# Ten 512-column products into a spare PSUM bank, ahead of every routing step's rank products

## The chip, the cores and the metric

The kernel runs on one core of a Trainium2 chip. Its time is the device time of one execution in microseconds (us), and lower is better. The engines are named as the profile names them: PE is TensorE (PEld its weight loads), DVE is VectorE, ACT is ScalarE, POOL is GpSimd and SP is SyncE.

## The reference, cut to what matters

50,000 rows of 256 numbers pass through a sparse message step over 25,000 edges and then through a feed-forward layer of eight experts. The router sends each row to one expert, an expert takes only a limited number of rows, and the rows beyond that limit pass unchanged.

```python
x = x + gnn(_layernorm(x), src, dst, edge_weight)       # segment sum of weighted neighbours
h = _layernorm(x)
logits = h @ gate_w + gate_b                            # 50000 x 8
idx = argmax(softmax(logits)); prb = its probability
one_hot = jax.nn.one_hot(idx, 8)
pos = (jnp.cumsum(one_hot, axis=0) * one_hot).sum(-1) - 1   # place in the expert's queue
kept = pos < C                                          # C = ceil(1.25 * 50000 / 8)
ybuf = relu(buf @ w1 + b1) @ w2 + b2                    # per expert, buf = the rows it took
x = x + nan_to_num(ybuf[idx, min(pos, C - 1)] * (prb * kept))
```

## The kernel before, in words

The program has three parts, one behind the other: the edge stage (25 steps), the routing stage (`route_tokens`, 49 steps of 1024 rows) and the experts stage. Each engine has its own stream of instructions in which nothing is reordered, and semaphores written by hand join the streams. The change touches PE's stream in the routing stage alone.

In the edge stage, PE makes 64 fp16 products of 256 columns in every step (`ps_sum`, L377), back to back, and then waits for the next step's masks. This stage matters here only because it shows what PE's clock does around such a burst.

In the routing stage step `s` goes through the engines in this way.

- SP loads the rows (`xt`) and the edge sums (`at`), and stores the sum to `out_x`.
- DVE adds them into `pay` (L662). `pay` has four buffers, so this add waits until the scatter of step s-4 has landed (`sent`). Behind the add, DVE first finishes an older step: `slot(s-2)` waits for PE's ranks of step s-2 (`ranked`), reads them (`place`, L734) and makes the row addresses `slot_i` (L749). Then come the statistics of step s (L668, L677) and the normalising factors (`t_shift`, L690), and last `choice(s-1)`: it waits for the logits of step s-1 (`gated`) and makes the one-hot choice `hot` (L724).
- ACT normalises the rows into `h` (L571), two of the eight groups at a time, and copies PE's transposes out of PSUM (`hT`, L567).
- PE (`body`) transposes `h` in four banks of four transposes (L620). Behind the second bank it makes the rank products of the step before (`rank(s-1)`: nine short products, L589 and L591), and behind each later bank the gate products of an earlier one (L605, 8 columns each, 32 instructions in a step). The last gate product raises `gated`.
- POOL scatters the step's rows to the experts' queues, with eight indirect DMAs (L540), as soon as `slot_i` is there.

So PE's ranks of one step stand on the way to the next one: the rank products feed `slot`, DVE makes the next step's statistics behind `slot`, ACT makes `h` from these, and PE's next transposes, with the next ranks behind them, need `h`.

Of the kernel before, what the change touches and what calls it, by code (L numbers as in the profile page):

```python
# [24 lines left out]
F32 = mybir.dt.float32  # L25
# [5 lines left out]
P = 128  # L31
# [29 lines left out]
def steps(eng, total, unroll, body):  # L61


    for r in range(unroll):
        body(0, r)
    with eng.Fori(1, total // unroll) as i:
        for r in range(unroll):
            body(i, r)
    for r in range(total % unroll):
        body(total // unroll, r)  # L70


def edge_and_constants(nc, ctx, t):
# [67 lines left out]
    BANKS = G * D // 512  # L141
    PER_BANK = G // BANKS
    turn = lambda i, r: (HOLD // INPUTS) * i + r // INPUTS
# [5 lines left out]
    with nc.Block() as block:  # L149
# [96 lines left out]
        def _(act):  # L246
# [16 lines left out]
            def copy_sums(i, r):  # L263
# [4 lines left out]
                for b in range(BANKS):  # L268
                    act.wait_ge(summed, BANKS * s + b + 1)
                    part = slice(b * PER_BANK, (b + 1) * PER_BANK)  # L270
                    act.activation(sums[:, r, part, :], ps_sum[:, part, :], ACT.Copy).then_inc(sums_out, 1)
# [83 lines left out]
        def _(pe):  # L355
            def body(i, r):
# [14 lines left out]
                for k in range(BANKS):  # L371

                    if not (isinstance(i, int) and s == 0):
                        pe.wait_ge(sums_out, BANKS * (s - 1) + k + 1)
                    for c in range(k * PER_BANK, (k + 1) * PER_BANK):
                        for b in range(G):
# [6 lines left out]
def route_tokens(nc, ctx, t):  # L383
# [52 lines left out]
    ones, before, ident, eps = t["ones"], t["before"], t["ident"], t["eps"]  # L436

    ps_T = ctx.enter_context(nc.psum_tensor("ps_T", [P, G * KD, P], F32))
    ps_L = ctx.enter_context(nc.psum_tensor("ps_L", [P, 512], F32))
    ps_R = ctx.enter_context(nc.psum_tensor("ps_R", [P, 512], F32))  # L440
    logits = ps_L[:, 0:G * E].rearrange("p (g e) -> p g e", g=G)
    ranks = ps_R[:, 0:(G + 1) * E].rearrange("p (g e) -> p g e", g=G + 1)

# [33 lines left out]

    BANKS = G * KD * P // 512
    PER_BANK = G * KD // BANKS

    with nc.Block() as block:

        @block.sync
        def _(sp):
            sp.dma_start(gw[:], gate_w.rearrange("(k p) e -> p k e", p=P)).then_inc(consts, 16)
            sp.dma_start(gb[:], gate_b.partition_broadcast(P)).then_inc(consts, 16)

            def load(i, r):
                s = RING * i + r

                if not (isinstance(i, int) and s < 2):
                    sp.wait_ge(x1_ready, s - 1)
                b = base_of(i, r)
                sp.dma_start(xt[:, r % 2], x[bass.ds(b, STEP), :].rearrange("(g p) d -> p g d", p=P))\
                    .then_inc(loaded[r % 2], 16)
                sp.dma_start(at[:, r % 2], agg[bass.ds(b, STEP), :].rearrange("(g p) d -> p g d", p=P))\
                    .then_inc(loaded[r % 2], 16)

            def store(i, r, b):
                sp.wait_ge(x1_ready, RING * i + r + 1)  # L500
                sp.dma_start(out[bass.ds(b, STEP), :].rearrange("(g p) d -> p g d", p=P), pay[:, r, :, 0:D])\
                    .then_inc(out_written[r], 16)

            load(0, 0)
            for r in range(1, RING):
                load(0, r)
                store(0, r - 1, base_of(0, r - 1))
            with sp.Fori(1, S // RING) as i:
                for r in range(RING):
                    load(i, r)  # L510
                    if r:
                        store(i, r - 1, base_of(i, r - 1))
                    else:
                        store(i - 1, RING - 1, base_of(i - 1, RING - 1))
            n = S // RING
            load(n, 0)
            store(n - 1, RING - 1, base_of(n - 1, RING - 1))

            sp.wait_ge(out_written[RING - 1], 16 * n)
            store(n, 0, base_of(n, 0))  # L520
            for r in range(RING):
                sp.wait_ge(out_written[r], 16 * (n + (r == 0)))
# [26 lines left out]
        def _(act):  # L549
            def body(i, r):  # L550
# [10 lines left out]
                def copy(k):  # L561
# [3 lines left out]
                    act.wait_ge(turned, BANKS * s + k + 1)  # L565
                    part = slice(k * PER_BANK, (k + 1) * PER_BANK)
                    act.activation(hT[:, part, :], ps_T[:, part, :], ACT.Copy).then_inc(hT_ready, 1)  # L567
# [11 lines left out]
        @block.tensor  # L579
        def _(pe):  # L580
            def rank(i, r):

                s = RING * i + r
                q = r % 2

                pe.wait_ge(hot_ready, s + 1)
                if not (isinstance(i, int) and s < 1):
                    pe.wait_ge(slot_ready, s)
                pe.matmul(ranks[:, 0:G, :], before[:], hot[:, q], start=True, stop=False, skip_group_check=True)  # L589
                for g in range(G):  # L590
                    last = pe.matmul(ranks[:, g + 1:G + 1, :], ones[:],  # L591
                                     hot[:, q, g, :].unsqueeze(1).broadcast_to([P, G - g, E]),
                                     start=False, stop=(g == G - 1), skip_group_check=True)
                last.then_inc(ranked, 1)

            def gate(s, k, i):
                pe.wait_ge(hT_ready, BANKS * s + k + 1)

                if not (isinstance(i, int) and isinstance(s, int) and s < 1):
                    pe.wait_ge(hot_ready, s)  # L600
                else:
                    pe.wait_ge(consts, 32)
                for g in range(k * G // BANKS, (k + 1) * G // BANKS):
                    for kd in range(KD):
                        last = pe.matmul(logits[:, g, :], hT[:, g * KD + kd, :], gw[:, kd, :],  # L605
                                         start=(kd == 0), stop=(kd == KD - 1))
                if k == BANKS - 1:
                    last.then_inc(gated, 1)

            def body(i, r):  # L610
                s = RING * i + r
                q = r % 2
                for k in range(BANKS):
                    pe.wait_ge(h_ready, BANKS * s + k + 1)

                    if not (isinstance(i, int) and s < 1):
                        pe.wait_ge(hT_ready, BANKS * (s - 1) + k + 1)
                    for n in range(k * PER_BANK, (k + 1) * PER_BANK):
                        g, kd = divmod(n, KD)
                        last = pe.transpose(ps_T[:, n, :], h[:, q, g, kd * P:(kd + 1) * P], ident[:])  # L620
                    last.then_inc(turned, 1)
                    if k == 1 and not (isinstance(i, int) and s < 1):
                        rank(*((i, r - 1) if r else (i - 1, RING - 1)))
                    if k:
                        gate(s, k - 1, i)
                gate(s, BANKS - 1, i)
            steps(pe, S, RING, body)
            rank(LAST // RING, 0)

        @block.vector  # L630
# [559 lines left out]
def build_program(nc, x, src, dst, edge_weight, gate_w, gate_b, w1, b1, w2, b2, out):  # L1190
# [12 lines left out]
    with ExitStack() as outer:  # L1203
        t["ident"] = outer.enter_context(nc.sbuf_tensor("ident", [P, P], F32))
        t["before"] = outer.enter_context(nc.sbuf_tensor("before", [P, P], F16))
        t["ones"] = outer.enter_context(nc.sbuf_tensor("ones", [P, P], F16))
        t["eps"] = outer.enter_context(nc.sbuf_tensor("eps", [P, 1], F32))
        for name, n in (("first_unit", E + 1), ("first_row", E), ("first_blank", E),
                        ("half_unit", E), ("half_row", E)):
            t[name] = outer.enter_context(nc.sbuf_tensor(name, [1, n], I32))  # L1210
        WF = w1.shape[1] * w1.shape[2] // P
        t["raw"] = outer.enter_context(nc.sbuf_tensor("raw", [P, 2 * WF], F32))
        with ExitStack() as ctx:
            edge_and_constants(nc, ctx, t)

        t["whi"] = outer.enter_context(nc.sbuf_tensor("whi", [P, 2, 2 * WF], F32R))
        t["wlo"] = outer.enter_context(nc.sbuf_tensor("wlo", [P, 2, 2 * WF], F32R))
        for phase in (route_tokens, run_experts):
            with ExitStack() as ctx:
                phase(nc, ctx, t)  # L1220
# [22 lines left out]
```

## Time and profile before

| what | value |
|---|---|
| median of three runs | 3410.81 us (3410.78 to 3413.04) |
| the profiled execution, and its span | 3410.61 us, 3408.9 us |
| mean granted PE clock in the span | 0.834 |
| PE, DVE, ACT, POOL busy | 83%, 66%, 45%, 52% |
| routing stage: first transposes to last scatter issue | 695.5 to 1296.6 us |

The profiled execution is 0.2 us from the median, so its stages can be read as those of the median. A granted clock of 1.00 is 2.4 GHz, one of 0.50 is 1.2 GHz. A busy share is that of one engine over the whole span; the three stages have different limits, so the routing stage is read by itself.

### The profile page before, as it was taken

To read this page: it belongs to the slowest core of one execution; us is meant where nothing else is said; L and a number is where in the kernel's file an instruction comes from. 1 tells how busy PE (TensorE), PEld (TensorE's weight loads), DVE (VectorE), ACT (ScalarE), POOL (GpSimd) and SP (SyncE) were. 2 spreads that over 40 slices of the span, in tenths; PEclk is the share of its full clock that TensorE was granted. 3 is DMA by queue.
4 is the path that set the end of the run, shared out by engine and by line. 5 is a ranking of instruction groups with operands and counts; after the bars stand their busy time and mean duration, and the time that the engine had idled before them with its cause. 6 is when DMAs were issued, how large, how long until landed. Compare 5 with 4: busy or idle time off the path is not lost.

```text
span 3408.9 us, 59978 instructions
## 1 busy us (share of the span) xinstructions
PE 2827.2 (83%) x18806; PEld 2602.6 (76%) x18807; DVE 2246.2 (66%) x5836; ACT 1532.6 (45%) x2638; POOL 1764.1 (52%) x1183
## 2 busy tenths in 40 slices
PE   5633434279888894999999999999999999999997
PEld 4523333278888883998989998898999899998987
DVE  7644544377777774676766776667776667666766
ACT  3321212145555552554544554454555445544553
POOL 6788888657777773334334333434333343334323
PEclk8766666655555556999999999999999999999999
DMA  9544444399999973112111111211211121111110
GB/s 381 149 71 78 73 79 90 40 295 315 307 309 292 282 241 117 50 55 72 46 60 63 50 46 52 71 60 41 75 46 42 61 70 46 42 60 46 47 46 32
DMA packets 306009, 374.79 MB, mean 110 GB/s; under 512 B 34887, under 2 KB 266340, under 8 KB 302608
## 3 DMA queue, kind: packets, MB, share of 16 engines
q1 hardware_dynamic: 228208, 228.71, 22.0%
q0 software_dynamic: 77728, 145.22, 15.6%
q8 instruction: 31, 0.51, 0.1%
q14 instruction: 42, 0.34, 0.0%
HBM read 185.42 MB, written 196.46 MB: 112 GB/s over the span
## 4 chain that ended last, share of the span: by engine, by line
PE 56%; DVE 4%; issue 1%; DMA 0%; DVEq 0%; SPq 0%; ACT 0%; POOL 0%; POOLq 0%; ACTq 0%
PE u_Y L1182 28%; PE u_H L1171 25%; PE u_T L1154 3%; DVE y L1111 1%; DVE yo L1130 1%; DVE yo L1127 0%; DVE y L1116 0%; DVE hn L1079 0%; DVE low L1121 0%; DVE hlo L1099 0%; DVE yo L1125 0%; DMA slots<-blank 0%; DMA u_pay<-slots 0%; DVE scales L1074 0%; DVEq L1079 0%
## 5 line engine op out<-in xcount | busy, mean ns | idle before, releaser
L1011 POOL DMA_INDIRECT out_x<-yo,u_token x348 | 669.0, 1923 | 1262.0 <-DVE yo L1132 1180.0
L1182 PE MATMUL u_Y<-whi,hhi 128*128 128x256 f32 x2784 | 784.4, 282 | 1.4 <-DVE hlo L1099 1.4
L1047 ACT ACTIVATE hm<-u_H,b1e 128x512 f32<-128x512 f32 (+1 forms) x736 | 487.9, 663 | 640.2 <-PE u_H L1171 627.1
L1182 PE MATMUL u_Y<-wlo,hhi 128*128 128x256 f32 x2784 | 775.4, 279 | 0.0
L1182 PE MATMUL u_Y<-whi,hlo 128*128 128x256 f32 x2784 | 774.8, 278 | 0.0
L1171 PE MATMUL u_H<-xhi,whi 128*128 128x512 f32 (+1 forms) x1472 | 563.8, 383 | 7.8 <-issue 5.3
L1171 PE MATMUL u_H<-xhi,wlo 128*128 128x512 f32 (+1 forms) x1472 | 562.2, 382 | 0.0
L1171 PE MATMUL u_H<-xlo,whi 128*128 128x512 f32 (+1 forms) x1472 | 560.5, 381 | 0.0
L540 POOL DMA_INDIRECT slots<-pay,slot_i x392 | 454.6, 1160 | 163.1 <-issue 122.9
L1182 PEld LDWEIGHTS u_Y<-whi,hhi 128*128 128x128 f32 x2784 | 528.5, 190 | 1.6 <-DVE hlo L1099 1.6
L1182 PEld LDWEIGHTS u_Y<-wlo,hhi 128*128 128x128 f32 x2784 | 529.5, 190 | 0.0
L1182 PEld LDWEIGHTS u_Y<-whi,hlo 128*128 128x128 f32 x2784 | 528.1, 190 | 0.0
L1111 DVE TENSOR_TENSOR y<-u_Y,b2e 128x256 f32<-128x256 f32 x348 | 123.9, 418 | 555.7 <-PE u_Y L1182 555.7
L1051 ACT ACTIVATE hhi<-hm 128x512 fp32r<-128x512 f32 (+1 forms) x736 | 448.7, 610 | 23.3
L1099 DVE TENSOR_TENSOR hlo<-hm,hhi 128x512 fp32r<-128x512 f32 (+1 forms) x736 | 455.3, 694 | 1.0 <-ACT hhi L1051 1.0
L226 POOL DMA_INDIRECT agg<-sums,target x200 | 326.9, 1634 | 66.5 <-issue 59.7
L605 PEld LDWEIGHTS ps_L<-gw,hT 128*128 128x128 f32 x1568 | 350.3, 332 | 0.1
L605 PE MATMUL ps_L<-gw,hT 128*128 128x8 f32 x1568 | 342.4, 352 | 0.0
L367 PE MATMUL ps_cnt<-ones,earlier 128*128 128x1 f16 x200 | 31.3, 168 | 364.8 <-DVE earlier L335 364.8
L1171 PEld LDWEIGHTS u_H<-xhi,whi 128*128 128x128 f32 x1472 | 277.0, 188 | 64.7 <-issue 9.6
L1171 PEld LDWEIGHTS u_H<-xlo,whi 128*128 128x128 f32 x1472 | 277.3, 188 | 53.7
L1171 PEld LDWEIGHTS u_H<-xhi,wlo 128*128 128x128 f32 x1472 | 277.6, 189 | 50.5
(137 smaller groups left out, 3907.2 us busy)
## 6 DMA issues: line engine op xcount, KB each, us to landing
xt<-in_x SPq DMA_DIRECT2D x49, 1024.0 KB
out_x<-pay SPq DMA_DIRECT2D x49, 1024.0 KB, 6.0
u_pay<-slots SPq DMA_DIRECT2D x93, 534.0 KB, 3.8
agg<-zeros SPq DMA_DIRECT2D x25, 1024.0 KB, 20.7
at<-agg SPq DMA_DIRECT2D x49, 512.0 KB
raw<-in_L_ffn_w POOLq DMA_DIRECT2D x14, 1024.0 KB, 6.5
src_row<-in_src SPq DMA_DIRECT2D x25, 512.0 KB, 4.9
slots<-blank SPq DMA_DIRECT2D x8, 801.0 KB, 5.2
```

The lines of the kernel that those rows point to most:

```text
L226: pool.indirect_dma_start(out=agg[:, :], out_offset=bass.IndirectOffsetOnAxis(ap=target[:, r, c:c + 1], axis=0), in_=sums[:, r, c, :], in_ ...
L540: pool.indirect_dma_start(out=slots[:, :], out_offset=bass.IndirectOffsetOnAxis(ap=slot_i[:, r, g:g + 1], axis=0), in_=pay[:, r, g, :], in ...
L605: last = pe.matmul(logits[:, g, :], hT[:, g * KD + kd, :], gw[:, kd, :], start=(kd == 0), stop=(kd == KD - 1))
L1011: pool.indirect_dma_start(out=out[:, :], out_offset=bass.IndirectOffsetOnAxis(ap=token[:, s:s + 1], axis=0), in_=yo[:, s, :], in_offset=No ...
L1047: act.activation(hm[:, f, cols], ps_H[:, f % 2, cols], ACT.Relu, bias=b1e[:, f:f + 1])\
L1051: act.activation(hhi[:, f, cols], hm[:, f, cols], ACT.Copy).then_inc(hhi_ready, 1)
L1099: v.tensor_tensor(hlo[:, f, cols], hm[:, f, cols], hhi[:, f, cols].bitcast(F32), ALU.subtract)\
L1111: last = v.tensor_tensor(y[:, s, :], ps_Y[:, s, 0:D], b2e[:], ALU.add)
L1130: v.copy_predicated(yo[:, used], finite[:, used], y[:, used]).then_inc(step, c.inc())
L1154: last = pe.transpose(ps_T[:, k, s * P:(s + 1) * P], hn[:, s, k * P:(k + 1) * P], ident[:])
L1171: last = pe.matmul(ps_H[:, f % 2, cols], w1_at(w, buf, k, f), a[:, k, cols], start=(j == 0), stop=(j == len(passes) - 1))
L1182: last = pe.matmul(ps_Y[:, s, 0:D], a[:, f, rows], w2_at(w, buf, f), start=(f == 0 and j == 0), stop=(f == KF - 1 and j == 2))
```

## The change

A fourth kind of PSUM tile, `ps_W`, takes one bank that was free. Ahead of every `rank` PE makes ten products into it, each of 512 columns in fp16: the weights are the constant `ones`, the moving side is the constant `before` read four times over. Nothing reads `ps_W`, and the ten products wait for nothing.

```diff
+    ps_W = ctx.enter_context(nc.psum_tensor("ps_W", [P, 4, P], F32))
...
     BANKS = G * KD * P // 512
     PER_BANK = G * KD // BANKS
+    FILL = 10
...
             def rank(i, r):

                 s = RING * i + r
                 q = r % 2

+                for _ in range(FILL):
+                    pe.matmul(ps_W[:], ones[:], before[:].unsqueeze(1).broadcast_to([P, 4, P]), start=True, stop=True)
                 pe.wait_ge(hot_ready, s + 1)
                 if not (isinstance(i, int) and s < 1):
                     pe.wait_ge(slot_ready, s)
```

PE's stream in one routing step, before: `ps_T` are the transposes, `ps_R` the ranks of the step before, `ps_L` the gate products.

```order
L620 MATMUL ps_T<-ident,h 128x128 x8
L589 MATMUL ps_R<-hot,before 128x64
L591 MATMUL ps_R<-hot,ones 128x64
...
L591 MATMUL ps_R<-hot,ones 128x8
L605 MATMUL ps_L<-gw,hT 128x8 x4
L620 MATMUL ps_T<-ident,h 128x128 x4
```

The same place in the changed kernel, whose lines stand two to four further down:

```order
L624 MATMUL ps_T<-ident,h 128x128 x8
L589 MATMUL ps_W<-before,ones 128x512 x10
L593 MATMUL ps_R<-hot,before 128x64
L595 MATMUL ps_R<-hot,ones 128x64
...
L595 MATMUL ps_R<-hot,ones 128x8
L609 MATMUL ps_L<-gw,hT 128x8 x4
L624 MATMUL ps_T<-ident,h 128x128 x4
```

The ranks, and everything that PE does behind them in the step, stand ten products later, and the eight transposes ahead of them where they stood. No other engine's stream is changed. There are 49 times ten new products: 48 steps have them behind their second bank of transposes, and ten more stand behind the last step's gate products, ahead of the last ranks.

## Rows read from the trace of the kernel before

**Rows 1.** The page's span in 40 equal slices: busy tenths, granted clock in tenths.

```profile
PE   5633434279888894999999999999999999999997
PEclk8766666655555556999999999999999999999999
```

**Rows 2.** Busy time by stretch: us of PE, PEld, DVE, ACT, POOL; clock, DMA, GB/s.

```profile
800.00:900.00 100.00, 90.78 (x490) 87.42 (x489) 73.82 (x295) 56.41 (x113) 76.62 (x68) 0.50 1.02 315
```

**Rows 3.** Waits, 720 to 1280 us: waiter, releaser, us in total, times, longest.

```profile
POOL slots L540 <- issue: 118.0, 369, 1.9
DVE pay L662 <- DMA slots<-pay,slot_i: 95.4, 40, 3.5
...
PE ps_T L620 <- ACT h L571: 60.4, 40, 3.3
...
POOL slots L540 <- DVE slot_i L749: 6.7, 5, 1.6
```

**Rows 4.** Groups of instructions, 720 to 1280 us: the scatter's busy us, mean ns.

```profile
L540 POOL DMA_INDIRECT slots<-pay,slot_i x374 | 437.1, 1169 | 124.7 <-issue 118.0 <-DVE slot_i L749 6.7
```

**Rows 5.** Timeline of one routing step: start us, length us, engine, instruction.

```profile
908.80 2.10 PE L620 MATMUL ps_T<-ident,h 128*128 128x128 f32 x8 [3.31 <-ACT h L571]
...
910.61 0.97 POOL L540 DMA_INDIRECT slots<-pay,slot_i  x1 [0.30 <-issue]
...
910.76 0.45 PE L591 MATMUL ps_R<-hot,ones 128*128 128x64 f16 x8
...
911.38 2.29 DVE L662 TENSOR_TENSOR pay<-xt,at 128x2048 f32<-128x2048 f32 x1 [2.42 <-DMA slots<-pay,slot_i]
...
911.89 2.63 POOL L540 DMA_INDIRECT slots<-pay,slot_i  x1 [0.30 <-issue]
...
913.59 0.23 DVE L734 TENSOR_TENSOR place<-ps_R,place 128x72 f32<-128x72 f32 x1
...
915.18 2.71 DVE L668 BATCH_NORM_STATS2 t_stats<-pay 128x6 f32<-128x256 f32 x8
...
920.71 2.10 PE L620 MATMUL ps_T<-ident,h 128*128 128x128 f32 x8 [1.17 <-ACT h L571]
```

**Rows 6.** Timeline, PE alone: a step in which PE never stops.

```profile
884.33 2.08 PE L620 MATMUL ps_T<-ident,h 128*128 128x128 f32 x8 [1.94 <-ACT h L571]
...
888.29 1.09 PE L620 MATMUL ps_T<-ident,h 128*128 128x128 f32 x4
...
894.90 1.09 PE L620 MATMUL ps_T<-ident,h 128*128 128x128 f32 x4
```

**Rows 7.** PE by stretch around edge steps' bursts: length, PE busy, clock, DMA, GB/s.

```profile
47.31:50.00 2.69, 2.69 (x16) 0.50 1.04 429
...
491.16:497.15 5.99, 5.99 (x32) 0.50 0.66 141
...
305.50:309.40 3.90, 3.90 (x22) 0.50 0.54 64
309.40:314.40 5.00, 5.00 (x47) 1.00 0.70 210
314.40:319.60 5.20, 0.17 (x2) 1.00 0.40 57
319.70:332.00 12.30, 0.00 (x0) 0.50 0.40 43
```

**Rows 8.** One such burst (timeline), and the line's durations (ns min/median/max).

```profile
305.51 9.05 PE L377 MATMUL ps_sum<-msg,same 128*128 128x256 f16 x64
```

```profile
L377 PE MATMUL ps_sum<-msg,same x1600: 272/273/418, 33.2 to 644.8; 128*128 128x256 f16 x178
```

**Rows 9.** Timeline of the experts stage: eight transposes of the same shape.

```profile
2018.09 1.04 PE L1154 MATMUL u_T<-ident,hn 128*128 128x128 f32 x8
```

**Rows 10.** Timeline: first transposes of step 1 and of step 48.

```profile
705.66 1.95 PE L620 MATMUL ps_T<-ident,h 128*128 128x128 f32 x8
```

```profile
1269.26 1.95 PE L620 MATMUL ps_T<-ident,h 128*128 128x128 f32 x8
```

## Prediction

> **What bounds the kernel now.** I read the span in 40 slices first [rows 1]. In the 10th to 15th slice, the routing stage, PE is busy for 8 to 9 tenths and yet its granted clock is 5 tenths, 1.2 GHz; in the experts stage, with a busy share little above it, the clock is full. So this is a stage in which PE looks like the limit and runs at half rate, which a change to PE's work can hurt or help. The table by stretch says the same of 100 us: PE 90.78 us busy, clock 0.50, and the DMA engines' share is 1.02 [rows 2].
>
> Next the waits of that stretch, to see who really waits last [rows 3]. POOL waits for `slot_i` for 6.7 us of 560; the rest of its idle time is its own issue, 118.0 us. With the scatters' busy 437.1 us [rows 4] that fills the stage: POOL is the limit, not PE. It shows upstream too: DVE's add stands 95.4 us for scatters to land, and PE stands 60.4 us for `h`. From step 1 to step 48 the steps are (1269.26 - 705.66) / 47 = 11.99 us apart [rows 10].
>
> What matters for this change is the slack of the loop that runs through PE's ranks. I read it from one step [rows 5]. From the first transposes to the end of the ranks: 908.80 to 911.21, 2.41 us. Then `place` could read them, but starts at 913.59, since DVE is in the add, which had waited 2.42 us for a scatter. From `place` over the statistics and `h` to the next step's first transposes: 913.59 to 920.71, 7.12 us. The loop itself is 2.41 + 7.12 = 9.53 us, and it turns once in 11.99 us: about 2.46 us are slack. PE has less to give: a step in which it never stops takes 884.33 to 894.90, 10.57 us [rows 6].
>
> **The change, step by step.** Removed: nothing. Moved: the ranks and PE's later work in the step, behind the ten products. Added: 49 x 10 products of 512 columns, one bank, no wait, no DMA, nothing on another engine.
>
> *Price of ten products.* The nearest rows are the edge stage's bursts, fp16 too, with 256 columns. One burst of 64 lasts 9.05 us [rows 8]; less the last one's own 0.27 that is 8.78 us for 63 spacings, of which 3.90 us ran at clock 0.50 and 4.88 at 1.00 [rows 7]. Counted at the full clock that is 3.90/2 + 4.88 = 6.83 us, 0.108 us each, and 0.217 at half; twice that for 512 columns. Ten cost 2.2 us at 2.4 GHz and 4.3 us at 1.2 GHz. Below nothing is excluded for the products themselves: they stand in the loop.
>
> *Which clock they get.* Everything hangs on this: 2.2 us fits into the slack of 2.46, 4.3 us doesn't. PE arrives at the products cold: the stage runs at 0.50 throughout, also where PE is busy without a pause, so transposes and 8-column products alone don't lift it [rows 1, 2, 6]. In the edge stage dense products do lift it, in each of 25 steps, but late: at the earliest 2.69 us after the burst's first product, at the latest 5.99 us, 4.24 us in the mean (the two ends and one between stand in [rows 7]). The products here last 4.3 us at half rate. By those 25 delays the clock rises inside them in 13 of 25 cases, and what is left then runs in half its time: the mean of (4.3 - delay)/2, nothing where the delay is longer, is 0.22 us. So the products cost 4.3 - 0.2 = 4.1 us, and the clock arrives about when they are done.
>
> What PE does behind them gains. In the step shown the clock stayed full for 5.2 us after the burst's end and had fallen at 319.7 [rows 7]. Eight transposes with the same weight loads take 1.04 us at the full clock against 2.10 with one pause at half [rows 5, 9]; whether the gate products halve too no row shows: from no change to half. PE's own step, 10.57 + 4.3 = 14.87 us all at half rate, loses 0.2 in the products and 0.9 from the last two banks of transposes, which leaves 13.8 if the gates gain nothing, and some 10 to 11 if they halve. I take the halving, by the transposes' row; then `gated` is early enough for `choice`.
>
> But this gain is not in the loop. Behind the ranks the loop goes over DVE and ACT, and before the next transposes the clock is down again: from the end of one step's products to the start of the next ones it is some 9 us, against 5.2 us.
>
> *The sum.* The loop becomes 9.53 + 4.1 = 13.6 us, longer than POOL's 11.99, so POOL begins to wait for `slot_i` and the add no longer waits for scatters. (13.6 - 11.99) x 47 = 76 us. At the end the last ten stand between the last gate and the last ranks, part of them beside `choice`: between 0 and 4.3 us, I take 1. 3410.6 + 77 = 3488 us, against the profiled execution's own 3410.61, which is 0.2 us from the median.
>
> *Bounds.* All ten at half rate: 9.53 + 4.3 = 13.83, +86 us. An earlier rise is the other bound. The eight transposes stand right ahead of the products. If they count towards the rise, the delays run from the first transpose, 1.9 us earlier, and the same mean gives a saving of 0.98 us: 12.85 us a step, +41 us, 3452 us. I hold this for the less likely, since transposes fill PE in this stage without lifting it. Also, an early rise shortens the step and brings the next one's products forward, so early rises can't all follow on each other.
>
> The Trainium skill, "TensorE: Matmul & The Clock Gate", Part 4: PE-mode transpose, says that the full clock does not engage for products in transpose mode; by that rule the time is the 3488 us above, and without it the 3452 us. The trace agrees as far as it goes, with 0.50 in a stage half made of transposes, but it has no row with transposes right ahead of dense products.
>
> **The rivals.**
>
> *PE becomes the limit, at half rate.* If the clock doesn't rise in the products, or falls right behind them, PE's step is 14.87 us: (14.87 - 11.99) x 47 = 135, about 3547 us. For it: the burst is half of the edge stage's in length, and short of the latest of the 25 delays. Against it: 13 of 25 delays end inside it, and in the others the step's ranks and transposes follow at once.
>
> *The clock stays up and the products are hidden.* At the full clock throughout, the loop is at most 9.53 + 2.2 = 11.7 us, under POOL's 11.99, and nothing changes: 3411 us. It needs PE still at 2.4 GHz when the next step's products begin. Against it stand the 5.2 us [rows 7] and the 9 us between bursts.
>
> The same page, under "Why this matters for your kernels", advises keeping TensorE busy without a break for the highest throughput. By that advice, if ten products are enough of it, this rival's time would come out. The trace speaks against it: PE is busy for 90.78 of 100 us and cold [rows 2].
>
> *Faster.* POOL is the limit, and not all of its 11.99 us is scatter: an issue takes 0.97 us plus 0.30, but the one that meets DVE's add takes 2.63 [rows 5], so eight unhindered ones are 10.2 us. If the clock stays up, so that the loop is 9.53 - 1 + 2.2 = 10.7 us, and the add falls between two issues, up to 1.2 us a step come back: 47 x 1.2 = 56, 3354 us. It decides only where the products cost under 2.4 us, and the add must also move, though the same scatters still release it.
>
> **How the numbers follow.** Near the forecast (3465 to 3505 us): 0.65. An earlier rise (3435 to 3465): 0.15. PE the limit (3505 to 3550): 0.09. Hidden: 0.08. Faster: 0.03. The range 3445 to 3515 us leaves out the last two and the far parts of the second and third, 2 in 10 in all. 0.2% is about 7 us, what a measurement here can tell from no change. Faster by more 0.03, within it 0.07 (hidden, less a little that ends just above), slower 0.90.
>
> **What would show it.** Right: steps of the routing stage 13 to 14 us apart; ten products that last about 4 us; a clock that goes up once in each step, near the end of the products, and is 0.50 when the next transposes begin; DVE's `place` waiting for PE's ranks, where it was the add for scatters; POOL waiting for `slot_i` by 1 to 2 us a step. Wrong: products of 0.22 us each from the first on (the clock held), steps of 15 us with `choice` waiting for the gates (PE the limit), or a stage of 12 us steps with the old waits.

## The result, and the profile after

The changed kernel takes 3490.73 us (median of 8 runs, 3489.64 to 3492.96), the kernel before 3412.85 us on the same chip. The ratio is 1.0228 with a 95% interval of 1.0217 to 1.0239: 2.3% slower. The forecast was 3488 us in a range of 3445 to 3515.

The page's 40 slices show at once where the clock went up. These are PE's busy tenths and the granted clock after the change.

```profile
PE   5633433288888885899999999999999999999998
PEclk9766766676666665999999999999999999999999
```

The routing stage, in the 9th to the 15th slice, ran at 5 tenths before [rows 1] and is at 6 to 7 now. For 100 us of the stage the table by stretch has:

```profile
800.00:900.00 100.00, 85.76 (x483) 62.38 (x484) 65.57 (x255) 50.50 (x100) 69.68 (x60) 0.65 0.87 269
```

PE, DVE, ACT, POOL and the DMA engines all have less to do in these 100 us than before [rows 2], although ten products are new in every step: the steps have become longer. So no engine became the limit; a chain through several engines did. The list of waits, 720 to 1350 us, names it:

```profile
DVE place L738 <- PE ps_R L595: 178.0, 46, 4.2
POOL slots L542 <- issue: 107.0, 326, 3.1
...
POOL slots L542 <- DVE slot_i L753: 92.2, 45, 2.7
...
DVE pay L666 <- DMA slots<-pay,slot_i: 6.8, 11, 1.4
```

Before, in 560 us, the add waited 95.4 us for scatters and POOL waited 6.7 us for `slot_i` [rows 3]. Now, in 630 us, DVE stands 178.0 us for PE's ranks, POOL 92.2 us for `slot_i`, and the add hardly waits at all. One step in the timeline, to be read against [rows 5]:

```profile
1005.00 2.10 PE L624 MATMUL ps_T<-ident,h 128*128 128x128 f32 x8 [1.65 <-ACT h L573]
...
1005.65 2.29 DVE L666 TENSOR_TENSOR pay<-xt,at 128x2048 f32<-128x2048 f32 x1 [0.49 <-DMA slots<-pay,slot_i]
...
1006.89 4.37 PE L589 MATMUL ps_W<-before,ones 128*128 128x512 f16 x10
...
1011.13 0.35 PE L595 MATMUL ps_R<-hot,ones 128*128 128x64 f16 x8
1011.34 1.04 PE L609 MATMUL ps_L<-gw,hT 128*128 128x8 f32 x8
1011.52 0.23 DVE L738 TENSOR_TENSOR place<-ps_R,place 128x72 f32<-128x72 f32 x1 [3.58 <-PE ps_R L595]
...
1014.05 0.97 POOL L542 DMA_INDIRECT slots<-pay,slot_i  x1 [2.72 <-DVE slot_i L753]
...
1018.79 2.08 PE L624 MATMUL ps_T<-ident,h 128*128 128x128 f32 x8 [1.81 <-ACT h L573]
```

The add ends at 1007.94, and DVE then waits for the ranks until 1011.52: from the transposes to `place` it is 6.52 us, where it was 2.41 to the end of the ranks. From `place` to the next transposes it is 7.27 us, about as before. The ten products last 4.37 us, that is, at half rate. Behind them the gates are quick, 1.04 us for eight against 1.85 at half rate. PE around its clock's changes, in the same steps and the two beside:

```profile
987.14:997.38 10.24, 8.60 (x31) 0.50 0.83 281
997.38:1000.79 3.41, 3.41 (x39) 1.00 1.01 246
1000.79:1011.03 10.24, 8.59 (x31) 0.50 0.83 282
1011.03:1014.44 3.41, 3.41 (x39) 1.00 0.99 249
1014.45:1024.68 10.23, 8.42 (x31) 0.50 0.85 282
1024.68:1031.50 6.82, 4.93 (x51) 1.00 1.01 293
```

The clock rises at 1011.03, when the ten products are all but done, serves the ranks, gates and later transposes for 3.4 us (6.8 in every fourth step, once the steps have settled), and is down again before the next transposes: 4.35 us before them in the step shown, and still 0.85 us before them where it stayed up for 6.8. The first transposes of steps 1 and 48:

```profile
705.49 1.95 PE L624 MATMUL ps_T<-ident,h 128*128 128x128 f32 x8
```

```profile
1346.35 2.10 PE L624 MATMUL ps_T<-ident,h 128*128 128x128 f32 x8 [1.69 <-ACT h L573]
```

(1346.35 - 705.49) / 47 = 13.64 us a step, against 11.99 [rows 10]: 47 x 1.65 = 77.5 us, nearly all of the 77.9 us between the medians. The profiled executions lie further apart, 3494.11 us against 3410.61; of these 83.5 us some 4.5 fall behind the routing stage, where the program was not changed.

### The profile page after: what moved, and what is told of

Same layout as the page of the kernel before. It is cut to its first block, busy times and chain, and to the rows that moved or that the text cites. A ratio compares the mean times of both kernels' runs of the same rounds, so it can differ in the third digit from the quotient of the medians.

```text
span 3492.3 us, 60958 instructions
## 1 busy us (share of the span) xinstructions
PE 2875.1 (82%) x19296; PEld 2519.6 (72%) x19297; DVE 2238.4 (64%) x5836; ACT 1534.9 (44%) x2638; POOL 1763.9 (51%) x1183
## 4 chain that ended last, share of the span: by engine, by line
PE 54%; DVE 4%; issue 2%; DVEq 0%; DMA 0%; SPq 0%; ACT 0%; POOL 0%; POOLq 0%; ACTq 0%
PE u_Y L1186 28%; PE u_H L1175 24%; PE u_T L1158 3%; DVE y L1115 1%; DVE yo L1134 1%; DVE yo L1131 1%; DVE y L1120 0%; DVE hn L1083 0%; DVE low L1125 0%; DVE hlo L1103 0%; DVE yo L1129 0%; DMA slots<-blank 0%; DMA u_pay<-slots 0%; DVE scales L1078 0%; DVEq L1083 0%
## 5 line engine op out<-in xcount | busy, mean ns | idle before, releaser
L1103 DVE TENSOR_TENSOR hlo<-hm,hhi 128x512 fp32r<-128x512 f32 (+1 forms) x736 | 447.8, 683 | 2.2 <-ACT hhi L1055 2.2
L367 PEld LDWEIGHTS ps_cnt<-ones,earlier 128*128 128x128 f16 x200 | 24.9, 131 | 371.7 <-DVE earlier L335 371.7
L624 PE MATMUL ps_T<-ident,h 128*128 128x128 f32 x784 | 165.6, 359 | 147.9 <-ACT h L573 147.9
```

Of the source, the lines that this page charges most:

```text
L367: last = pe.matmul(ps_cnt[:, c:c + 1], earlier[:, h, c, :], ones[:, 0:1], start=(c == 0), stop=True)
L1103: v.tensor_tensor(hlo[:, f, cols], hm[:, f, cols], hhi[:, f, cols].bitcast(F32), ALU.subtract)\
```

## The experiments

The theory: the loop through the ranks sets the step, with the ten products in it at half rate. The rivals: PE's length of step counts, wherever the products stand; PE at half rate is the limit; the loss is on POOL's side. In the diffs `...` in a call stands for operands left as in the change. All times are medians, with the ratio to the kernel before on the same chip.

**The ten products behind the ranks.**

```diff
-                for _ in range(FILL): pe.matmul(ps_W[:], ...)
                 ...
                 last.then_inc(ranked, 1)
+                for _ in range(FILL): pe.matmul(ps_W[:], ...)
```

> The same ten products stand behind the ranks instead of ahead of them. Theory (the loop through the ranks): they are out of the loop, which stays 9.5 us; PE's step is some 10 to 11 us, since what follows the products runs at the full clock, so POOL's 11.99 us a step stay the limit and the time is that of the kernel before, 3412 us within 8. Rival (the length of PE's step is what counts, wherever the products stand): as slow as the change, about 3490 us. Second rival (PE at half rate throughout, 14.87 us a step): about 3548 us.

3411.30 us, 1.0004 (0.9994 to 1.0014). The same ten products, nine instructions later, cost nothing that can be measured. PE in one step, and the add's wait, 720 to 1280 us:

```profile
954.02 2.10 PE L624 MATMUL ps_T<-ident,h 128*128 128x128 f32 x8 [0.79 <-ACT h L573]
...
955.98 0.45 PE L593 MATMUL ps_R<-hot,ones 128*128 128x64 f16 x8
956.29 2.84 PE L598 MATMUL ps_W<-before,ones 128*128 128x512 f16 x10
```

```profile
DVE pay L666 <- DMA slots<-pay,slot_i: 95.5, 40, 4.2
```

The add's wait is back at 95.5 us. POOL is the limit again. The theory holds, and both rivals on PE fall.

**Products as long, that leave the clock alone.**

```diff
-                    pe.matmul(ps_W[:], ones[:], before[:]..., start=True, stop=True)
+                    pe.matmul(ps_W[:, 0, 0:E], ident[:], gw[:, 0, :], start=True, stop=True)
```

> The ten products of 512 columns become ten fp32 products of 8 columns with a constant as weights, of the gate products' kind: as long at half rate (twenty instructions of 0.213 us, 4.3 us), but of a kind that leaves the clock at 0.50 in this stage. Theory: the clock no longer rises, nothing behind the products gets faster, and PE becomes the limit: 10.57 + 4.3 = 14.8 to 14.9 us a step, 3545 to 3550 us. Rival (only the products' length in the loop counts, the clock behind them is worth nothing): 13.8 us a step, about 3497 us.

3535.52 us, 1.0361 (1.0344 to 1.0378), some 10 us under the range expected. The stretch 760 to 1260 us:

```profile
760.00:1260.00 500.00, 500.00 (x2650) 500.00 (x2650) 311.70 (x1233) 225.95 (x452) 322.42 (x278) 0.50 0.81 250
```

PE is busy for 500 of 500 us at 0.50, and the steps are 14.52 us, all alike. So PE is the limit when nothing lifts its clock, and the clock that the dense products (those of 512 columns) raise is what spares the change this further loss. The reckoned 14.87 was too long by 0.35 us, of which two terms make up most: the ten products hold PE for 4.13 us (981.64 to 985.77) and not for 4.3, and the 10.57 us of [rows 6] have a pause between the two banks of transposes, which a PE that is late doesn't make; from the first of these to what follows them it is 1.74 us here and 1.87 there.

**Sixteen products, five, eight, twenty.** Only `FILL` changes.

```diff
-    FILL = 10
+    FILL = 16
```

> Sixteen products instead of ten, 6.9 us at half rate. If only dense products lift the clock, as the rule on transposes has it, the delays of the edge stage run from the first product and the mean cost is 6.9 - 1.3 = 5.6 us, 15.1 us a step, about 3560 us. If the eight transposes right ahead count too, the clock rises inside the products in every step and they cost at most 4.6 us, 14.1 us a step, about 3513 us, or less: if a step's end and the rise pull each other into a fixed distance, the six more products could cost next to nothing, and the time stays at that of the change, 3490 us.

> Five products, 2.15 us at half rate. Theory: the loop is 9.53 + 2.15 = 11.7 us, within the slack under POOL's 11.99; PE's own step is 12.7 us if the clock never rises and less if it does, so the time is that of the kernel before or up to some 10 us above it, 3412 to 3424 us. Rival (each product costs the same, no slack): half of the change's loss, 3452 us. Rival (PE at half rate is the limit): 12.7 us a step, 3447 us.

> Twenty products ahead of the ranks, 8.7 us at half rate and 4.3 at full. From ten to sixteen the time did not move. Theory: the clock rises between the end of the transposes and some 4 us later, and the rest runs at full: the cost is (8.7 + the rise's delay behind the transposes) / 2, 5.3 to 6.4 us with a delay of 2 to 4, and the loop 14.9 to 15.9 us: 3550 to 3595 us. Rival (the flat stretch goes on, the step is held by something else than the products): 3492 us.

> Eight products ahead of the ranks, 3.5 us at half rate and 1.7 at full. By the same reckoning as for twenty, (3.5 + the rise's delay behind the transposes) / 2 with delays of 1.5 to 3.5: 2.5 to 3.5 us, a loop of 12.0 to 13.0 us, 3412 to 3460 us. Rival (the flat stretch from ten to sixteen reaches down to eight): 13.65 us a step, 3490 us.

| products | time, us | ratio to before | us a step (steps 5 to 47) |
|---|---|---|---|
| 5 | 3414.85 | 1.0013 (1.0003 to 1.0022) | 12.01 |
| 8 | 3438.28 | 1.0079 (1.0062 to 1.0095) | 12.51 |
| 10 (the change) | 3490.73 | 1.0228 (1.0217 to 1.0239) | 13.65 |
| 16 | 3493.81 | 1.0241 (1.0224 to 1.0258) | 13.65 |
| 20 | 3570.67 | 1.0467 (1.0450 to 1.0485) | 15.36 |

Five are hidden but for 4.6 us, as the slack says. Eight and twenty fall into their ranges. Of the three outcomes named for sixteen it is the last: six more products cost nothing that can be measured. The timeline of a step with sixteen, and the clock around it:

```profile
962.98 2.09 PE L624 MATMUL ps_T<-ident,h 128*128 128x128 f32 x8 [2.41 <-ACT h L573]
964.86 4.31 PE L589 MATMUL ps_W<-before,ones 128*128 128x512 f16 x16
```

```profile
959.50:966.25 6.75, 4.34 (x18) 3.10 (x18) 5.34 (x22) 4.50 (x10) 5.64 (x4) 0.50 0.78 260
966.30:973.05 6.75, 6.75 (x58) 5.20 (x55) 3.45 (x15) 2.06 (x4) 3.88 (x4) 1.00 0.97 279
973.20:979.85 6.65, 4.43 (x18) 3.18 (x18) 5.39 (x22) 4.52 (x10) 5.70 (x4) 0.50 0.77 263
979.95:986.70 6.75, 6.75 (x57) 5.24 (x56) 3.48 (x15) 1.99 (x4) 3.88 (x4) 1.00 1.00 288
```

Sixteen last 4.31 us, no longer than ten. The clock rises between 966.25 and 966.30, 1.4 us behind the first of them, and most of them run at full rate. No burst of the edge stage was followed by a rise so soon, 2.69 us at the earliest [rows 7]: something ahead of the products must have counted, and PE made eight transposes there. In both kernels the rise stands at the same place of each step and the steps are 13.65 us long; only that place differs, 1.4 us behind the first product with sixteen and 4.1 with ten. A likely reason, not shown: if the rises keep their distance, a step that met its rise earlier would be shorter, so the next one would begin earlier against the next rise and run longer at half rate. The first steps show it coming to rest: in the next run below the rise comes 1.9, 3.0 and 3.6 us behind the first added product in the first three steps and 4.0 to 4.2 us in every step from the sixth on; with sixteen products it goes 2.8, 2.2, 1.9 and then stays between 1.4 and 1.5. What fixes the length at 13.65 no run tried.

**Transposes in place of dense products.**

```diff
-    FILL = 10
+    FILL = 20
...
-                    pe.matmul(ps_W[:], ones[:], before[:]..., start=True, stop=True)
+                    pe.transpose(ps_W[:, 0, :], ident[:], ident[:])
```

> The ten dense products become twenty more transposes of a constant, of the same shape as the eight ahead of them: 20 x 0.213 us at half rate, as long as ten dense products. If transposes leave the clock at 0.50 (the Trainium skill, "TensorE: Matmul & The Clock Gate", Part 4: PE-mode transpose), this run looks like the ten short products: 14.5 us a step, about 3535 us, no rise in the stage. If a run of transposes without a break lifts the clock as dense products do, it looks like the change: a rise in every step near the end of the twenty, 13.65 us a step, about 3490 us.

3490.64 us, 1.0236 (1.0219 to 1.0253): the change's own time. In one step the twenty last as long as ten dense products, and the clock rises as they end:

```profile
962.02 2.09 PE L624 MATMUL ps_T<-ident,h 128*128 128x128 f32 x8 [1.80 <-ACT h L573]
963.90 4.32 PE L589 MATMUL ps_W<-ident 128*128 128x128 f32 x20
```

```profile
957.80:967.90 10.10, 8.30 (x39) 7.95 (x39) 6.15 (x24) 5.64 (x12) 8.10 (x7) 0.50 0.84 279
968.00:971.30 3.30, 3.30 (x39) 3.29 (x38) 2.65 (x12) 0.75 (x2) 1.27 (x2) 1.00 1.00 252
```

So a run of transposes lifts the clock. In the Trainium skill, "TensorE: Matmul & The Clock Gate", Part 4: PE-mode transpose says that the full clock does not engage for products in transpose mode. This run differs, and the measurement decides, as far as these are such products: the program makes them with `pe.transpose`, and the profile lists them as MATMUL without their mode.

**The clock held up.** Four more products ahead of each of the four banks of gate products, 26 in a step.

```diff
             def gate(s, k, i):
                 ...
+                for _ in range(4): pe.matmul(ps_W[:], ...)
                 for g in range(k * G // BANKS, (k + 1) * G // BANKS):
```

> The ten products stay where the change put them, and four more of the same kind stand ahead of each of the four banks of gate products: 26 a step. Theory (the price is the clock at which the products in the loop run, not their number): the dense products no longer end early in the step, the clock stays up for most of it or all, the ten ahead of the ranks cost about 2.2 us each step, the loop is some 11 us and POOL's 11.99 us are the limit again: 3405 to 3425 us, though PE has more to do than in any other run. Rival (each product costs PE time): at least the change's loss and up to 26 x 0.217 us more at the full clock, 3490 us or more.

3418.46 us, 1.0024 (1.0014 to 1.0034). PE's clock over 500 us, and the ten products ahead of the ranks:

```profile
760.00:1260.00 500.00, 473.59 (x3444) 344.24 (x3442) 373.19 (x1496) 269.78 (x539) 386.36 (x333) 0.99 0.95 297
```

```profile
938.13 2.32 PE L589 MATMUL ps_W<-before,ones 128*128 128x512 f16 x10
```

With 26 products the kernel loses 8 us, with ten 78: at the full clock the ten ahead of the ranks take 2.32 us and fit into the slack of 2.46. They do so in 44 of the 49 steps; in the other five, around dips of the clock, they take 3.1 to 4.1 us. What a product in the loop costs is set by the clock that it meets.

**POOL's share of the step.** DVE's add in four parts, in the kernel before; then together with the ten products behind the ranks, and ahead of them; last in eight parts, with the products behind.

```diff
-                v.tensor_tensor(pay[:, r, :, 0:D], xt[:, q], at[:, q], ALU.add).then_inc(x1_ready, 1)
+                for g in range(0, G, 2):
+                    last = v.tensor_tensor(pay[:, r, g:g + 2, 0:D], xt[:, q, g:g + 2], at[:, q, g:g + 2], ALU.add)
+                last.then_inc(x1_ready, 1)
```

> The kernel before, without any added product; DVE's add into pay is made in four instructions of two groups each, of some 0.6 us, instead of one of 2.29. It tries the first step of the argument, that POOL is the routing stage's limit and that the scatter issue which meets the add (2.63 us against 0.97) is part of its 11.99 us. Theory: POOL waits for a part of the add only, some 0.5 to 1.2 us a step come back, down to 10.8 to 11.5 us a step, with PE's 10.57 us as a floor: 3355 to 3390 us. If DVE gives way only behind all four parts, or if PE is the limit: no change, 3410 us within 7.

> The add in four parts, and the ten dense products behind the ranks. With the add in parts alone a step was 11.44 us and DVE began to wait for the gate products, so PE at half rate, 10.57 us a step, is nearly the limit there. Theory: behind the ranks the products cost the loop nothing, and the clock that they raise shortens the gates, so PE drops out; what is left is POOL, 8 x (1.03 + 0.30) = 10.6 us: 3345 to 3375 us, faster than the add in parts alone. Rival (the clock is worth nothing in this stage): 3389 us as without the products.

> The add in four parts, and the ten products ahead of the ranks as in the change. Theory: with the products ahead the loop through the ranks sets the step, not POOL, so a POOL that needs less changes nothing: 13.65 us a step, 3485 to 3495 us, though the same edit took 22 us from the kernel before. Rival (the loss is on POOL's side, by another meeting of add and scatter): some 20 us less than the change, 3470 us.

> As the run with the add in four parts and the ten products behind the ranks, with the add in eight parts of 0.3 us. If POOL is still held by the part of the add that it meets, it is a little faster than with four, by up to 0.2 us a step or 10 us; if not, the same or slower by the fixed cost of four more instructions on DVE.

In parts alone: 3389.14 us, 0.9940 (0.9923 to 0.9956), at the slow end of the range expected, and 11.44 us a step. The scatter issues, 760 to 1220 us, and the one that meets the add:

```profile
L540 POOL DMA_INDIRECT slots<-pay,slot_i x323 | 333.5, 1032 | 128.2 <-issue 97.7 <-DVE slot_i L751 30.4
```

```profile
904.67 1.50 POOL L540 DMA_INDIRECT slots<-pay,slot_i  x1 [0.30 <-issue]
```

A mean issue takes 1032 ns against 1169 [rows 4], the one beside the add 1.50 us against 2.63 [rows 5], and none beside an add takes over 1.51. POOL was the limit, and its meeting with the add was part of it.

With the products ahead of the ranks: 3490.92 us, 1.0234 (1.0217 to 1.0251), the change's time again, though POOL now needs less (1039 ns a mean issue). DVE still waits for the ranks, here in 760 to 1220 us:

```profile
DVE place L740 <- PE ps_R L595: 127.8, 34, 3.9
```

So the loop, not POOL, sets the changed kernel's step.

With the products behind the ranks: 3386.49 us, 0.9920 (0.9903 to 0.9937). I had expected 3345 to 3375; it can't be told from the add in parts alone. Raising the clock did shorten PE's part (DVE's waits for gate products fell from 35.7 to 9.9 us), but the add's wait for scatters grew from 23.6 to 40.0 us, all in 760 to 1220 us:

```profile
DVE pay L667 <- DMA slots<-pay,slot_i: 40.0, 20, 3.6
...
DVE lg L707 <- PE ps_L L609: 9.9, 20, 0.5
```

```profile
760.00:1220.00 460.00, 386.32 (x2676) 298.91 (x2677) 368.08 (x1563) 261.22 (x520) 331.22 (x319) 0.80 0.99 313
```

The DMA engines are busy for 0.99 of it. That they are the next limit fits, but it is not shown: their share was 0.97 over this stretch in the kernel before and 1.00 with the add in parts alone, so the share doesn't tell the cases apart, and no run here takes bytes away. Eight parts are no better: 3390.93 us, 0.9940 (0.9923 to 0.9956).

## Why the prediction was right

- *POOL is the limit before, with some 2.4 us of slack in the loop.* Right: five products are hidden but for 4.6 us, and a shorter meeting of scatter and add makes the kernel before faster.
- *Ten products cost 4.1 us in the loop.* Right: 6.52 us to `place` for 2.41 to the ranks' end. The step was forecast at 13.6 us and is 13.64. In part that is luck: sixteen products give the same step, so this sum is not all that holds it there, and what else does stays open.
- *The clock arrives when they are done, and is down before the next transposes.* Right, as the stretches show.
- *Why it arrives so late.* Here the step "transposes don't count towards the rise", which the prediction held for the likelier, failed: they do, by the run with twenty transposes and by the rise 1.4 us behind the first of sixteen products. The row that it went by was weaker than it says: transposes are not half of PE's work in the stage before, but hold 3.65 of the 10.57 us of [rows 6] (each bank taken up to the next instruction), with 8-column products between the banks. The lower bound made from it, 3452 us with rises spread evenly as in the edge stage, did not come all the same, since the rises aren't spread evenly: every step meets its rise at the same, late place. The remark that early rises can't all follow on each other was nearer to the truth than the mean over 25 delays, which hit the size by luck.
- *PE behind the products.* The gates did nearly halve, 1.85 to 1.04 us for eight. PE at half rate as the limit was mis-sized: 14.52 us a step, with products that leave the clock alone, not 14.87.
- *The end.* From the first transposes of step 48 to the end of the last scatter issue it is 29.2 us, 27.3 before: 1.9 us for the 1 taken.
- *The rivals.* "Hidden" has the condition that was named for it: with the clock held at 0.99 the ten products cost nearly nothing. That the time before can be beaten on POOL's side was right too, but without any clock: by the add in parts.

## What to carry to other kernels

A dummy product that is to warm TensorE can have a price wherever it stands on a chain from one step to the next: count that chain's slack, and the product's length at the clock at which it starts. Put such products behind the instruction for which others wait, not ahead of it; here that alone was worth some 77 us (77.9 lost ahead of the ranks, 1.0 behind them, each against the kernel before on its chip). And ask first whether the engine that they speed up is the one that is waited for last: in this stage POOL was, and neither placement made the kernel faster.

## What the runs showed of the hardware that was not expected

A run of 28 fp32 transposes raised TensorE's clock in every step, though the same transposes, mixed with 8-column products, left it at 0.50 in a stage in which PE was busy for 90 of 100 us. With ten and with sixteen dense products the step was 13.65 us, and the rise stood 4.1 and 1.4 us behind the first one. A scatter issue that begins while DVE's add of two SBUF tensors runs is held until the add is through: in the changed kernel all 46 of them ended 0.84 us behind it and took 1.89 to 3.09 us for 0.97, while none of the 42 that had begun just before an add was held. With the add in four parts they took at most 1.51 us.
